# Perceiver block on one core: Gelu's table loaded behind the attention loop, a GpSimd power in place of an exponential, one copy for the maxima's rows, two small jobs at other places

## The edit

Five edits. (1) Behind the loop ScalarE runs a Gelu of two elements of `zero`, with no semaphore wait of its own. (2) `least` leaves ScalarE; GpSimd raises `exp(SCALE)` (a constant tile of 32 columns, set at the start) to the power `low`, right behind its last square root, when `low` is there. (3) `turn` doesn't transpose into bf16 any more: it puts the query rows of the group (256 columns) through the identity into an fp32 bank and adds the turned maxima by two more matmuls; `rows` copies the whole of it, 128 partitions by 256 columns, in one instruction. (4) The small job "qkT" goes from t = 45 to t = 47. (5) `normed(1, [0])` goes from behind `maxima(52)` to behind `maxima(51)`.

```diff
-        SMALL_AT = {34: "sums", 36: "heads", 39: "proj", 41: "normed", 43: "qkv", 45: "qkT"}
+        SMALL_AT = {34: "sums", 36: "heads", 39: "proj", 41: "normed", 43: "qkv", 47: "qkT"}
...
+            pool.memset(expo[:, 64:96], float(np.float32(np.exp(SCALE))))
...
             pool.tensor_tensor(n32, n32, expo[:, 32:64], ALU.pow).then_inc(s["nrm"], 1)
+            pool.wait_ge(s["lowa"], 1)
+            pool.tensor_tensor(n32, expo[:, 64:96], low[:].rearrange("p b h -> p (b h)"), ALU.pow).then_inc(s["okc"], 1)
...
                 maxima(u)
-                if u == 52:
+                if u == 51:
                     normed(1, [0])
...
-            def least():
-
-                act.wait_ge(s["lowa"], 1)
-                act.activation(nrm[:], low[:], ACT.Exp, scale=SCALE).then_inc(s["okc"], 1)
-
...
-                for a in range(2):
-                    last = act.activation(
-                        qst[HALF * a:HALF * a + M_ROWS, r:r + 2, b * S:(b + 1) * S],
-                        ps[HALF * a:HALF * a + M_ROWS, bank, 0:128].bitcast(bf16).rearrange("p (r n) -> p r n", r=2), ACT.Copy)
-                last.then_inc(s["mrow"], 1)
+                act.activation(qst[:, r:r + 2, b * S:(b + 1) * S], ps[:, bank, 0:2 * S].rearrange("p (r n) -> p r n", r=2),
+                               ACT.Copy).then_inc(s["mrow"], 1)
...
+            act.activation(zero[:, B:2 * B], zero[:, 0:B], ACT.Gelu)
             act.wait_ge(d_const, 16 * N_CONST)
...
                 gelu(j)
-                if j == 26:
-                    least()
...
                 bank_free(("turn", g))
+                bank, b, r0 = EBANK["turn", g], g // NG, 2 * (g % NG)
+                pe.matmul(ps[:, bank, 0:2 * S], identb[:], qst[:, r0:r0 + 2, b * S:(b + 1) * S], start=True, stop=False)
                 for r in range(2):
-                    last = pe.transpose(ps[:, EBANK["turn", g], 64 * r:64 * r + 64].bitcast(bf16), mpad[:, g % 2, r, :], identb[:])
+                    last = pe.matmul(ps[:, bank, S * r:S * r + S], mpad[:, g % 2, r, :], identb[:], start=False, stop=(r == 1))
                 last.then_inc(s["mT"], 1)
```

More of the change, by code:

```diff
@@ L107, in build @@
         zero = sb("zero", [128, 8])
-        expo = sb("expo", [128, 64])
+        expo = sb("expo", [128, 96])
         st = sb("st", [128, B, 6])
```

## The computation

```python
x = x + xattn(layernorm(x), ctx)        # softmax(q k^T / sqrt(8)), clipped from below at 1e-12, then renormalised
x = x + attn(layernorm(x))              # softmax(q k^T * 8**-0.5 + alibi)
x = x + ffn(layernorm(x))

def ffn(x):
    logits = -sum((x - keys)**2) + x @ rw.T + rb
    w = softmax(top_k(logits, 4))
    hidden = gelu(x @ w1[e].T + b1[e])   # for all 16 experts e
    return sum_over_chosen(w * (hidden @ w2[e].T + b2[e]))
```

## The kernel as it stood

| | before |
|---|---|
| median of three runs | 219.44 us (215.56 to 219.81) |
| the profiled execution | 215.47 us |
| its span, first to last instruction | 213.7 us |
| PE busy | 190.7 us (89%) |
| ACT busy | 149.1 us (70%) |
| DVE busy | 146.4 us (69%) |
| POOL busy | 76.0 us (36%) |
| granted TensorE clock | 0.999 |
| Loop t = 0 to 63, first scores to last values | about 39.6 to 130.0 us |
| experts, first `up` to last `weighted` | 132.5 to 209.6 us |

### Its profile

How to read it: one execution, slowest core, us unless ns; L and a number is a source line. 1 busy time by engine, 2 the same in 40 slices (tenths; PEclk the granted TensorE clock), 3 DMA queues, 4 the chain that set the end, 5 groups by cost and what they waited for, 6 DMA issues and landing times.

```text
span 213.7 us, 6350 instructions
## 1 busy us (share of the span) xinstructions
PE 190.7 (89%) x2551; PEld 131.4 (61%) x2551; DVE 146.4 (69%) x263; ACT 149.1 (70%) x331; POOL 76.0 (36%) x111
## 2 busy tenths in 40 slices
PE   4799899699999989979899999799889999999691
PEld 1345436355555545435454667697769998999681
DVE  5286499999999988988999846746983447212120
ACT  4677684589999988857798972977664645367760
POOL 6123689989889970110200001510000114090000
PEclk9999999999999999999999999999999999999999
DMA  6935332237347322257787712300000000000000
GB/s 115 303 123 216 115 94 92 90 100 272 104 112 200 106 88 83 95 164 213 213 325 231 232 38 77 123 2 0 3 0 3 0 0 15 0 2 3 0 0 25
DMA packets 8690, 21.26 MB, mean 100 GB/s; under 512 B 1664, under 2 KB 2784, under 8 KB 8656
## 3 DMA queue, kind: packets, MB, share of 16 engines
q1 hardware_dynamic: 7344, 19.47, 28.7%
q0 software_dynamic: 592, 0.74, 1.5%
q10 hardware_dynamic: 720, 0.59, 0.8%
HBM read 17.52 MB, written 3.28 MB: 97 GB/s over the span
## 4 chain that ended last, share of the span: by engine, by line
PE 67%; DVE 14%; ACT 8%; issue 3%; DMA 3%; POOL 2%; ACTq 1%; DVEq 0%
PE ps L1271 14%; PE ps L1520 12%; PE ps L1252 10%; PE ps L1553 9%; PE ps L1214 6%; DVE mx L597 5%; PE ps L1119 4%; DMA wks<-in_wk 3%; PE ps L1126 2%; ACT cT L1052 2%; PE ps L1138 2%; PE ps L1411 2%; POOL wr L495 1%; DVE sm L708 1%; ACT ex L1030 1%
## 5 line engine op out<-in xcount | busy, mean ns | idle before, releaser
L597 DVE TENSOR_REDUCE mx<-ps 128x2 f32<-128x1024 f32 x64 | 75.2, 1220 | 7.0 <-PE ps L1214 6.8
L1030 ACT ACTIVATE ex<-ps 128x512 f32<-128x512 f32 x128 | 69.5, 595 | 14.4 <-PE ps L1252 11.3
L1271 PE MATMUL ps<-ex,vau 128*9 128x128 f32 x1024 | 40.0, 274 | 0.5 <-ACT oS L1042 0.4
L1520 PE MATMUL ps<-xT,w1s 128*128 128x128 f32 x256 | 34.4, 278 | 1.5 <-ACT cT L1052 1.3
L1520 PEld LDWEIGHTS ps<-xT,w1s 128*128 128x128 f32 x256 | 31.1, 192 | 2.9 <-ACT cT L1052 2.1
L803 DVE SCALAR_TENSOR_TENSOR xs<-ps,wr,xs 128x128 f32<-128x128 f32 x32 | 11.2, 350 | 31.4 <-PE ps L1553 31.3
L1271 PEld LDWEIGHTS ps<-ex,vau 128*9 128x9 f32 x1024 | 22.0, 90 | 16.1 <-ACT ex L1030 11.7
L1052 ACT ACTIVATE ex<-ps,b1s 128x128 f32<-128x128 f32 x64 | 18.2, 371 | 12.9 <-PE ps L1520 12.7
L1252 PE MATMUL ps<-qst,kst 64*128 64x128 bf16 x512 | 25.5, 217 | 1.3 <-ACT ex L1030 0.9
L1214 PE MATMUL ps<-kst,qst 64*128 64x512 bf16 x128 | 25.1, 380 | 1.6 <-DVE mx L597 1.6
L1252 PEld LDWEIGHTS ps<-qst,kst 64*128 64x128 bf16 x512 | 16.0, 93 | 16.4 <-ACT ex L1030 11.2
(11 more groups left out here) (207 smaller groups left out, 251.7 us busy)
## 6 DMA issues: line engine op xcount, KB each, us to landing
kst<-parts_d SPq DMA_DIRECT2D x84, 64.0 KB
w1s<-in_w SPq DMA_DIRECT2D x8, 512.0 KB, 4.4
kst<-in_w SPq DMA_DIRECT2D x8, 512.0 KB, 4.6
parts_d<-w1s SPq DMA_DIRECT2D x4, 768.0 KB, 3.7
cT<-in_ctxT SPq DMA_DIRECT2D x3, 512.0 KB, 5.2
cT<-in_ctxT SPq DMA_DIRECT2D x2, 256.0 KB, 5.0
picks<-in_pick ACTq DMA_DIRECT2D x1, 384.0 KB, 5.4
qkvs<-in_qkvw POOLq DMA_DIRECT2D x1, 192.0 KB, 3.4
```

The lines of the kernel that those rows point to most:

```text
L597: dve.tensor_reduce(out=mx2[:, b, 2 * pair:2 * pair + 2, f], in_=ps[:, bank:bank + 2, :], axis=AX.X, op=ALU.max).then_inc(s["redA"], 1)
L1030: act.activation(ex[:, e % NE, :], ps[:, EBANK["exp", e], :], ACT.Exp, scale=SCALE).then_inc(s["exp"], 1)
L1271: last = pe.matmul(ps[32 * j:32 * j + DK + 1, 7, 128 * hg:128 * hg + 128], vau[:, NK * b + c, GH * hg + j, :], ex[:, (2 * t + j % 2) % NE, ...
L1520: last = pe.matmul(ps[:, SELF[j % 2], 128 * n:128 * n + 128], w1s[:, f0:f0 + 128], xT[:, (b % B) * S:(b % B + 1) * S], start=True, stop=True)
```

## A guess before measuring

In the loop TensorE, VectorE and ScalarE were all nearly full, so only idle TensorE or VectorE time on the chain could be gained: 1.84 + 1.25 + 0.2 + 1.7 = 5.0 us, from 215.47 to 210.5 us, range 208.9 to 215.6.

## Measured

New time over old: 0.976, so faster.

| | before | after |
|---|---|---|
| median of the runs of this comparison | 217.56 us (215.56 to 219.81, 4 runs) | 210.48 us (210.37 to 213.67, 4 runs) |
| the profiled execution | 215.47 us | 210.37 us |
| its span | 213.7 us | 208.4 us |
| PE, ACT, DVE, POOL busy | 190.7, 149.1, 146.4, 76.0 us | 190.9, 143.6, 145.7, 81.5 us |

The ratio of after to before is 0.976, with an interval of 0.9731 to 0.9788: the kernel is faster. The medians of four runs differ by 7.1 us for that reason; the profiled executions differ by 5.10 us, and in later comparisons the kernel before had medians of 215.33, 215.53 and 215.66 us over 24, 21 and 9 runs.

The account below looks back on a forecast made before the run.

Parts of the forecast that it names:

- 4.0 higher: Whole execution: the median may fall among slower runs, as two of three before did, giving 214.5 us with the same gain.
- The ends of the terms: Low and high estimates given for single gains; the forecast's own range from them was 209.0 to 212 us.
- `least`, 1.84 forecast: Between `gelu(26)` and `gelu(27)`: moving the exponential to GpSimd removes TensorE's idle ahead of `down(27)`, gaining 1.84 us.
- rival 2: Near `least`: GpSimd's new power holds VectorE's `weighted`, losing about 1.8 us, for 212.3 us; chance 0.05.
- Gelu's table, 1.25 forecast: Behind the loop: the table load moves into ScalarE's idle time, so the first Gelu and `up(2)` start earlier, gaining 1.25 us.
- The turns and the small jobs, 0.2 and 1.7 forecast: In the loop: 0.2 us from one copy per turn, 1.7 of VectorE's 1.9 us idle at batch 0's small jobs.
- the projection's 0.3: At 90.71: the projection waits for turn 5's bank; shorter copies give about 0.3 of its 0.4 us wait.
- Scores(49): Takes the bank of "qkT" and needs `kq` by then; margin a few tenths, a wait there would mean the forecast was wrong.
- the one on the copy: Turns 1 to 3: ScalarE sets the group period, so 0.36 us each, 1.1 in all, lost at turn 4 waiting for GpSimd.
- Rival 1: In the loop: close engines give the gain back, 0.3 instead of 1.9 us, for 212.1 us; chance 0.25.
- Rival 3: At `check`: GpSimd's power is long for such exponents; over 14 us eats all 5.0 us gained; chance 0.03.
- Rival 4: At the turns: extra matmul costs 0.3 us each and the copy gains nothing, 1.5 us less, 212.0 us; chance 0.07.

Follow-up runs that it names:

- e1_gelu: Kernel before with only the two-element Gelu behind the loop added; ratio 0.9924 to the kernel before.
- e6_qkt: Kernel before with only the small job "qkT" moved from t = 45 to t = 47; ratio 1.0003 to the kernel before.
- e3_copy: Kernel before with only query rows and turned maxima put in one bank and copied by one 128x256 copy; ratio 0.9988 to the kernel before.
- e9_oldcopy: Changed kernel with the single wide copy undone (two copies per turn, transposes instead of matmuls); median 211.34 us, ratio 0.9788 to the kernel before.
- e8_twopow: Changed kernel with GpSimd's new power done twice, one behind the other; ratio 0.9848 to the kernel before.
- e7_alibi: Changed kernel with GpSimd's long ALiBi product moved behind the terms of turn 4; median 209.99 us, ratio 0.9746 to the kernel before.
- e13_alibi_again: Changed kernel with GpSimd's ALiBi product behind the terms of turn 4, run again for a second profile; median 209.97 us, ratio 0.9732 to the kernel before.
- e2_least: Kernel before with only GpSimd's power in place of ScalarE's exponential in `least`; median 213.03 us, ratio 0.9893 to the kernel before.
- e4_jobs: Kernel before with only "qkT" moved to t = 47 and `normed` moved behind `maxima(51)`; ratio 0.9955 to the kernel before.
- e11_twice: Changed kernel with the wide copy done twice in each turn; ratio 0.9797 to the kernel before.
- e12_thrice: Changed kernel with the wide copy done three times in each turn; ratio 0.9825 to the kernel before.

## Afterwards

### Why the prediction was right

The forecast was 210.5 us from a sum of 5.0 us. The profiled execution gained 5.10. The stretch that the edits touch gained 4.83 of the forecast's 5.0; the other 0.46 of the 5.29 in the span lie ahead of the split and behind the last `weighted`, and that they bring the total back to the forecast is luck. Luck too is the median of 210.48: the forecast said that it could as well stand 4.0 higher, and only one of its four executions was a late one, against two of the four before. The ends of the terms are added up wrongly there: 1.84 with 0.9 to 1.3, -0.2 to 0.5 and 0.3 to 2.1 makes 2.84 to 5.74, which is 209.7 to 212.6 us and not 209.0 to 212; the result lies inside both. Term by term:

- **`least`, 1.84 forecast, 1.92 in the change, 1.91 alone (both from the first `weighted` on).** The step was right: the idle time of TensorE read off one row was the gain, and the other 1.0 us, ScalarE's slack, gave nothing. The power took its 5.43 us. Timeline of the changed kernel:

```profile
183.78 5.43 POOL L510 TENSOR_TENSOR nrm<-nrm,expo 128x32 f32<-128x32 f32 x1 [8.37 <-DVE nrm L593]
...
189.74 5.43 POOL L512 TENSOR_TENSOR nrm<-expo,low 128x32 f32<-128x32 f32 x1 [0.53 <-DVE low L635]
189.90 0.35 DVE L806 SCALAR_TENSOR_TENSOR xs<-ps,wr,xs 128x128 f32<-128x128 f32 x1 [0.24 <-PE ps L1549]
...
197.31 0.18 DVE L640 SCALAR_TENSOR_TENSOR qbk<-sumq,nrm 128x32 f32<-128x32 f32 x1
```

  The power ends at 195.17, 2.1 us ahead of `check` (2.2 forecast). `weighted` takes its 0.35 beside it, which settles rival 2. The Trainium skill ("SBUF — State Buffer", section on SBUF's two separate sides) names two classes of VectorE instructions that GpSimd excludes: those with two SBUF inputs, and those in a 2-port performance mode. The trace agrees for the first: the split of group 0, of that class, again took 1.06 beside a GpSimd product, and `weighted`, which reads PSUM and one SBUF tile, isn't in it. Of the second nothing is read here.
- **Gelu's table, 1.25 forecast, 1.28 in the change, 1.27 alone.** VectorE didn't hold it back; the first `weighted` gained all of it. Timeline of the changed kernel:

```profile
127.59 1.28 ACT L1038 ACT_TABLE_LOAD   x1
...
128.89 0.20 ACT L1038 ACTIVATE zero<-zero 128x2 f32<-128x2 f32 x1
...
131.92 2.20 ACT L1048 ACTIVATE cT<-ps,b1s 128x128 f32<-128x128 f32 x8 [2.82 <-PE ps L1516]
```

  The Trainium skill ("ScalarE: Activation LUTs", What ACT_TABLE_LOAD costs) adds a drain of some 1380 ns to each load. The load agrees (1.28). The drain doesn't show: the dummy ran 0.01 us behind the load, e1_gelu gained 1.27 us where load and drain would be 2.66, and between the two Gelus around `least` lay 2.84 us with both loads in them, where two loads and drains would be 5.3.
- **The turns and the small jobs, 0.2 and 1.7 forecast, 1.63 together up to the end of the loop.** The sum is 0.27 high. At `xn` TensorE's idle time fell from 1.42 to 0.26 as forecast, and at turn 6 its weight load waits 0.21 for GpSimd's terms, where the turn waited 0.95 for `kq`. Timeline of the changed kernel:

```profile
93.41 0.30 PE L1385 MATMUL ps<-ident,xn 128*128 128x128 f32 x1 [0.26 <-DVE xn L540]
...
97.04 0.29 DVE L693 TENSOR_TENSOR rope<-ps,rot 128x128 f32<-128x128 f32 x1 [0.19 <-PE ps L1389]
...
101.08 0.28 PE L1227 MATMUL ps<-qst,identb 128*128 128x256 bf16 x1
...
103.42 0.68 DVE L702 TENSOR_TENSOR kq<-ps,quart 128x512 f32<-128x512 f32 x1
```

  VectorE's waits of the rows of before are gone for `xs`, `xT` and `cT`, and 0.6 became 0.2 for `rope`; against that, 0.20 came for the maximum behind turn 5 (89.48, for TensorE), where the longer turn delays a unit. That is the loss on the projection's 0.3. Scores(49) didn't wait for `kq`. I had given "qkT" a share of the 1.7: it is little alone (nothing at the end of e6_qkt, of which 0.1 to 0.2 may be hidden) and some 0.11 beside edit 5 (1.24 less 1.13). What carries the jobs is `xn`. That edit 4 also keeps the gain of the copy alive at turn 6 fits with e3_copy and e9_oldcopy, but their differences are of the size of the 0.3 by which two profiles of one loop differ.

**The step that failed** is the one on the copy: "with 0.74 for the copies that is the period of a group, so ScalarE sets it, and turns 1 to 3 could give 0.36 each, 1.1 in all", lost at turn 4. The small total was right by luck, its reason wrong. ScalarE had no gap, yet it didn't set the period; 9.20 and 0.74 are 9.94, and a group lasted 9.86. The copies filled a wait of fixed length between two exponentials, and a group got shorter by 0.05, not 0.36. So there were 0.2 us to be lost at turn 4 and not 1.1 (ScalarE's copy of turn 3 stands at 32.87 from the split, 33.05 before), and in this profile they weren't lost: GpSimd too was 0.2 sooner, and turn 4 starts at 42.31 in place of 42.53, TensorE idle 0.63 ahead of it (0.60 before). In e8_twopow, with the same loop, it starts at 42.60. That GpSimd holds turn 4 was right: with its long product out of the way the turn and all up to turn 6 came 0.54 to 0.56 us earlier (e7_alibi, e13_alibi_again). A share of the copy came at the small jobs, in all 0.2 to 0.4 (e9_oldcopy).

Rival 1 (the loop gives the jobs back, 1.6 us less) didn't come about, though e6_qkt shows it at small scale. Rival 3 (a long power) is ruled out by its 5.43; the forecast of what it would cost was right in e8_twopow: nothing for the first 2.1 us, and then another 1.85 us that are absorbed; only the first to stand on TensorE is the product for `count` and not `down(30)`. Rival 4 took 0.2 at turn 5 in place of 1.5.

### What to carry to other kernels

An engine without gaps need not set the pace: look whether its neighbour instruction fills a wait between two others that would stand there anyway, here last exponential, scores into its bank, next exponential (0.61 us), and price a shorter copy only beyond that wait. Idle times read off one row of the bottleneck engine, where nothing with a fixed time stands behind them, came through to within 0.1 us (1.84 to 1.92, 1.25 to 1.28); idle times in a loop whose second engine is 97% busy came through for the first edit only. Measure stretches between two instructions of the same name: the start of this kernel differs by up to 4.7 us from one execution to the next, more than any edit. And before a few tenths are put down to an edit, look at two profiles of the same loop: here they differed by 0.3 us because GpSimd stood for a transfer that landed late.

### What the runs showed of the hardware

**The start.** One late execution was profiled, that of e2_least, and it lost its time on TensorE before 20 us. The same four fp32 matmuls of the keys, first in e4_jobs, TensorE's timeline:

```profile
7.05 1.98 PE L1119 MATMUL ps<-cT,wks 128*128 128x512 f32 x4 [0.60 <-DMA wks<-in_wk]
```

In the kernel before, the same:

```profile
7.19 3.78 PE L1119 MATMUL ps<-cT,wks 128*128 128x512 f32 x4 [0.71 <-DMA wks<-in_wk]
```

And in e2_least, whose execution was the late one, further on:

```profile
16.34 2.08 PE L1120 MATMUL ps<-cT,wks 128*128 128x512 f32 x2
18.20 1.84 PE L1127 MATMUL ps<-wvs,cT 128*128 128x128 f32 x8
```

Two of the first and eight of the second take 1.13 and 1.05 us in the changed kernel at 14.24 and 15.20. So TensorE runs at about half speed up to about 7 us in one execution, 12 in most, 20 in the late one; the granted clock of the windows there says 1.00 in all of them, so it doesn't show this one, and what it comes from is open. The splits of group 0 stand at 34.18, 35.27 and 38.88.

**The clock inside the kernel.** In three of the profiles the granted clock fell to 0.50 (1.2 in place of 2.4 GHz) for 3.4 us in the middle of the work: e7_alibi and e9_oldcopy at 130.9 and 131.3, e13_alibi_again at 114.2. Windows of e7_alibi (columns as in rows 1):

```profile
130.00:131.00 1.00, 1.00 (x10) 0.94 (x8) 0.56 (x3) 0.00 (x0) 0.00 (x0) 0.94 0.78 98
131.00:132.00 1.00, 1.00 (x6) 1.00 (x6) 0.65 (x3) 0.00 (x0) 0.00 (x0) 0.50 0.97 393
132.00:133.00 1.00, 1.00 (x7) 1.00 (x6) 0.00 (x0) 0.22 (x1) 0.00 (x0) 0.50 1.01 406
133.00:134.00 1.00, 1.00 (x6) 1.00 (x7) 0.64 (x3) 0.92 (x4) 0.18 (x1) 0.50 0.40 148
134.00:135.00 1.00, 1.00 (x9) 1.00 (x9) 0.23 (x1) 0.34 (x2) 1.00 (x1) 0.86 0.07 29
```

It costs 1.3 us: from the table load behind the loop to the last `weighted` e7_alibi and e9_oldcopy took 77.95 and 77.96, the changed kernel, e11_twice, e12_thrice and e13_alibi_again 76.62 to 76.64. Ahead of the fall in e7_alibi TensorE did what it did in the changed kernel, with the same idle times (0.18 at 127.69, 0.27 at 129.68), and there the clock stayed at 1.00. The other five runs of e7_alibi took 209.71 to 210.06 and the profiled one 211.76, those of e13_alibi_again 209.46 to 210.23 and 211.83. What decides whether and where it falls is open; a single profile with such a stretch has to be compared station by station.
